# ScalarE's state rates and the loads of small parameters and first step weights, moved behind the first images

### What is the reference?

```
r = silu(xn @ W_spa.T + b_spa)            # 1024 x 1024, one row per channel
r = silu(einsum('bcs,oc->bos', r, W_res)) # 128 x 128 over the channels
x = x + silu(s + r)                       # s: the result of the two blocks
```

### Which lines change?

Two things move in the program; no operation is added or left out in the source.

The issue of `w_x`, of the ten small parameters (`load_parameters`) and of the nine first step weights (`load_weights`) leaves the place ahead of SyncE's image loop. The parameters are issued in the pass b = 1, behind `load_image(3)`, and the weights in the pass b = 2, behind `load_image(4)`. Within each group the order is kept.

On ScalarE, the wait for `s_small`, the exponential and the multiplication by -1 move from ahead of `normalise(0)` to behind the loop over the images, ahead of the wait for the last stores.

```
--- before.py
+++ after.py
@@ -413,6 +413,25 @@
                             sp.wait_ge(s_pt, b - 1)
                         sp.dma_start(xin[b % 2], x_in[b]).then_inc(s_px[b % 2], 16)
 
+                def load_parameters():
+                    load_x(0)
+                    for m in range(2):
+                        with nc.allow_non_contiguous_dma(reason="small parameters, one to a partition"):
+                            for to, of in ((conv_w[:, m], w[m]["convw"].rearrange("(k p) o t -> p k (o t)", p=P)),
+                                           (conv_b[:, m], w[m]["convb"].rearrange("(k p) -> p k", p=P)),
+                                           (dt_b[:, m], w[m]["bdt"].rearrange("(k p) -> p k", p=P)),
+                                           (rate[:, m], w[m]["Alog"].rearrange("(k p) t -> p k t", p=P)),
+                                           (skip[:, m], w[m]["D"].rearrange("(k p) -> p k", p=P))):
+                                sp.dma_start(to, of).then_inc(s_small, 16)
+
+                def load_weights():
+                    for n in range(WIN):
+                        load_in(n)
+                    for c in range(WOUT):
+                        load_out(c)
+                    load_dt(0)
+                    load_dt(1)
+
                 load_image(0)
                 load_image(1)
                 for n in range(2):
@@ -421,23 +440,12 @@
                 sp.dma_start(b_spa, a["b_spa"].rearrange("(o n) -> o n", o=1)).then_inc(s_pw, 16)
                 sp.dma_start(w_res, a["w_resT"]).then_inc(s_pw, 16)
                 sp.dma_start(w_mid[:], a["w_midT"]).then_inc(s_pw, 16)
-                load_x(0)
-                for m in range(2):
-                    with nc.allow_non_contiguous_dma(reason="small parameters, one to a partition"):
-                        for to, of in ((conv_w[:, m], w[m]["convw"].rearrange("(k p) o t -> p k (o t)", p=P)),
-                                       (conv_b[:, m], w[m]["convb"].rearrange("(k p) -> p k", p=P)),
-                                       (dt_b[:, m], w[m]["bdt"].rearrange("(k p) -> p k", p=P)),
-                                       (rate[:, m], w[m]["Alog"].rearrange("(k p) t -> p k t", p=P)),
-                                       (skip[:, m], w[m]["D"].rearrange("(k p) -> p k", p=P))):
-                            sp.dma_start(to, of).then_inc(s_small, 16)
-                for n in range(WIN):
-                    load_in(n)
-                for c in range(WOUT):
-                    load_out(c)
-                load_dt(0)
-                load_dt(1)
                 for b in range(B):
                     load_image(b + 2)
+                    if b == 1:
+                        load_parameters()
+                    if b == 2:
+                        load_weights()
                     if b % 4 == 3:
                         sp.wait_ge(s_xs, b + 1)
                         sp.dma_start(xt_d[b // 4], xT[:, b // 4 % 2]).then_inc(s_xst[b // 4 % 2], 16)
@@ -806,10 +814,6 @@
                         s_.wait_ge(s_rs, n - B + 1)
                         s_.activation(xo[n % 2], xo[n % 2], ACT.Silu).then_inc(s_v, 1)
 
-                s_.wait_ge(s_small, 160)
-                s_.activation(rate[:], rate[:], ACT.Exp).then_inc(s_rate, 1)
-                s_.wait_ge(s_rate, 1)
-                s_.mul(rate[:], rate[:], -1.0).then_inc(s_rate, 1)
                 s_.wait_ge(s_const, 2)
                 normalise(0)
                 normalise(1)
@@ -822,6 +826,10 @@
                     if b >= 2:
                         s_.wait_ge(s_rst[b % 2], 16 * (b // 2))
                     s_.activation(r2[b % 2], in_ps[:].rearrange("p h n -> p (h n)"), ACT.Silu).then_inc(s_r2, 1)
+                s_.wait_ge(s_small, 160)
+                s_.activation(rate[:], rate[:], ACT.Exp).then_inc(s_rate, 1)
+                s_.wait_ge(s_rate, 1)
+                s_.mul(rate[:], rate[:], -1.0).then_inc(s_rate, 1)
                 for x in range(2):
                     s_.wait_ge(s_rst[x], 16 * B // 2)
                 for t in range(STEPS):
```

### What does the profiler show before the change?

How to read it: one execution, slowest core, us unless ns; L and a number is a source line. 1 busy time by engine, 2 the same in 40 slices (tenths; PEclk the granted TensorE clock), 3 DMA queues, 4 the chain that set the end, 5 groups by cost and what they waited for, 6 DMA issues and landing times. The chain is left out here.

```text
span 4398.5 us, 30087 instructions
## 1 busy us (share of the span) xinstructions
PE 2938.8 (67%) x9220; PEld 1502.9 (34%) x9220; DVE 2992.7 (68%) x4591; ACT 1543.2 (35%) x2215; POOL 1333.3 (30%) x1388
## 2 busy tenths in 40 slices
PE   4888899799999998999656334544554553554019
PEld 1333344344444443433226222322222232232019
DVE  6999858787888786986754545654654664565465
ACT  1222225444444454445434123323322322332117
POOL 0000000000000000000002477777777777777600
PEclk8888899899999999999875567766776776777559
DMA  4111322364645454645757311111111111111237
GB/s 144 58 58 53 127 94 81 107 189 131 183 140 177 145 170 144 188 135 177 251 192 219 58 27 49 42 37 44 46 37 44 46 37 37 34 18 17 23 127 287
DMA packets 342679, 458.36 MB, mean 104 GB/s; under 512 B 83156, under 2 KB 257110, under 8 KB 333688
## 3 DMA queue, kind: packets, MB, share of 16 engines
q1 hardware_dynamic: 296760, 416.46, 29.2%
q0 software_dynamic: 45760, 40.00, 5.7%
HBM read 342.80 MB, written 113.51 MB: 104 GB/s over the span
## 5 line engine op out<-in xcount | busy, mean ns | idle before, releaser
L1449 POOL DMA_INDIRECT got<-scratch_tab,src_at x1280 | 1223.1, 956 | 390.1 <-issue 378.5
L587 PE MATMUL in_ps<-xT,w_in 128*128 128x512 f32 x2048 | 936.7, 610 | 4.4 <-issue 4.4
L1396 PE MATMUL hid_ps<-tokens,w 128*128 128x512 f32 x512 | 316.6, 751 | 862.1 <-ACT hid L1615 841.8
L546 POOL MEMSET w_in<- 1x128 int32 x1 | 0.2, 195 | 2064.2 <-PE in_ps L587 2064.2
L587 PEld LDWEIGHTS in_ps<-xT,w_in 128*128 128x128 f32 x2048 | 393.9, 196 | 484.4 <-issue 484.4
L604 PE MATMUL out_ps<-w_out,act 128*128 128x512 f32 x1024 | 472.9, 608 | 68.1 <-issue 35.9
L899 DVE TENSOR_TENSOR keys<-keys 128x1024 f32<-128x1024 f32 x380 | 464.2, 1222 | 10.7 <-ACT keys L713 9.5
L900 DVE TENSOR_TENSOR keys<-keys 128x1024 f32<-128x1024 f32 x380 | 464.0, 1221 | 0.0
L1544 DVE TENSOR_TENSOR hold<-by_value,is_loop 128x256 f32<-128x256 f32 x20 | 8.5, 426 | 631.1 <-ACT by_value L1626 631.1
L1396 PEld LDWEIGHTS hid_ps<-tokens,w 128*128 128x128 f32 x512 | 108.8, 236 | 956.6 <-ACT hid L1615 851.7
L1626 ACT ACTIVATE by_value<-got 128x1536 f32<-128x1536 f32 x20 | 80.6, 4028 | 771.6 <-DMA got<-scratch_tab,src_at 771.6
(11 more groups left out here) (267 smaller groups left out, 4078.0 us busy)
## 6 DMA issues: line engine op xcount, KB each, us to landing
w_out<-in_m_WoutT SPq DMA_DIRECT2D x256, 512.0 KB, 4.6
w_in<-in_m_WinT SPq DMA_DIRECT2D x128, 512.0 KB, 4.0
scratch_y<-ys SPq DMA_DIRECT2D x25, 1024.0 KB, 4.0
got<-scratch_tab,src_at POOLq DMA_INDIRECT x1280
xT<-scratch_xt SPq DMA_DIRECT2D x8, 2048.0 KB, 10.0
scratch_sz<-zst SPq DMA_DIRECT2D x64, 256.0 KB, 5.3
gz<-scratch_sz SPq DMA_DIRECT2D x64, 256.0 KB, 5.0
tokens<-scratch_y SPq DMA_DIRECT2D x16, 1024.0 KB, 9.3
```

The costliest lines, as they stand in the source:

```text
L587: last = t_.matmul(in_ps[:, z, :], w_in[:, n % WIN, k, :], xT[:, s % 2, k, :], start=(k == 0), stop=(k == KC - 1))
L1396: last = t.matmul(hid_ps[:, f], w1[:, e, f * P:(f + 1) * P], tokens[:, g * QW:(g + 1) * QW], start=True, stop=True)
L1449: g.indirect_dma_start(got[:, y, t, :], None, tab_d[:, :], bass.IndirectOffsetOnAxis(ap=src_at[:, y, t:t + 1], axis=0))\
```

### How fast was the old version?

| what | value |
|---|---|
| median of three runs | 4398.14 us |
| the profiled execution, its own time | 4400.41 us |
| its span in the trace | 4398.5 us |
| busy: PE / DVE / ACT / POOL | 2938.8 / 2992.7 / 1543.2 / 1333.3 us |
| granted TensorE clock, mean | 0.81 |
| HBM read / written | 342.80 / 113.51 MB |

### What happened to the run time?

The kernel now needs 0.61% less time.

The changed kernel takes 4371.29 us (median of four runs, 4369.79 to 4374.28), beside 4397.2 us for the kernel before (four runs, 4394.29 to 4399.58). The ratio is 0.9939, 95% interval 0.9925 to 0.9953: 27 us faster, between 21 and 33 (the two medians are 25.9 us apart). The forecast was 28.25 us, and 4369.9 us for the time.

A forecast was written before the change was run, and what follows sets the result against it. VectorE was taken to pace the images after waiting 28.7 us for ScalarE's square root, held by the small loads. Gain 28.25 us, nothing added: 4398.14 - 28.25 = 4369.9 us, range 4358 to 4386.

The forecast's parts named there:

- VectorE's hole in front of L889: VectorE's 28.7 us wait for ScalarE's square root of image 0, forecast to fall to 0.45 us: gain 28.25 us.
- ScalarE's first table load ends at 0.74 + 1.28 = 2.02 us and is then one for the square root: At the kernel's start: the square root's table is loaded by 2.02 us, long before image 0's statistics at 8.79 us.
- Nothing is lost there: Moved weights and parameters: first read where the steps begin, at 455 us, hundreds of microseconds after landing; no cost.
- the covers: SyncE's moved issues: 43 us to spare before the first result store, 17 us before the second; no cost.
- the bound of 8.3: Small packets beside VectorE's key operations: zero cost taken, at most 8.3 us if VectorE stood still throughout.
- The covers held as read: Behind the images, 1.80 us of rate operations fit ScalarE's 12.03 us wait; a 1.28 us table load fits 1.57 us idle.
- TensorE as the pace: Rival for the image stage: TensorE paces, so only its 15.7 us gain counts, 4382.4 us; chance 0.05.
- The gain absorbed whole: Rival: a later stage keeps its place in time, or the compiled program keeps rate operations first; 4398 us, chance 0.05.
- The fallen clock: Rival: TensorE's clock falls to its lower level in the image stage, 14.7 us more per image, 4576 us; chance 0.06.
- A lower clock in the same stretch: Sign that the prediction is wrong: a lower granted clock in the same stretches as before; no size given.

The follow-up runs named there:

- rate_only: Kernel before with only the rate operations moved behind the images, all loads left in place: 4372.18 us, ratio 0.9945.
- wait_kept: Rate operations moved behind the images and loads as before, but the wait for the small loads kept ahead of the first square root: 4395.70 us, ratio 0.9995 to before.
- spa_late: Changed kernel with parameters and first weights issued ahead of w_spa, so TensorE's first multiplications start late: 4370.72 us, ratio 0.9942 to before.
- small_last: Kernel before with the nine first weight loads (3.5 MB) issued ahead of the ten small loads: 4409.60 us, ratio 1.0031.
- table_early: Changed kernel plus one square root of a constant on ScalarE ahead of image 0's: 4371.89 us, ratio 0.9944 to before.
- loads_only: Loads moved (parameters behind image 2, weights behind image 4), rate operations left ahead of the first square root: 4398.20 us, ratio 1.0004 to before.
- head_short: Changed kernel plus the early constant square root, edges issued ahead of image 1, image 1's statistics behind the third key operation: 4368.28 us, ratio 0.9943 to before.

### Why was the prediction right?

**The wait.** It put the gain at VectorE's hole in front of L889 and took the rest of the kernel as a chain that follows. rate_only and wait_kept show the first: the gain comes with the operations alone and goes with their wait alone. spa_late shows that the chain hangs on VectorE and not on TensorE, and small_last that a delay at its head reaches the end, whole or for the most part.

**The size.** 28.25 us was forecast for the first key operation and 26.78 came. The step that failed is "ScalarE's first table load ends at 0.74 + 1.28 = 2.02 us and is then one for the square root". The load ran behind the statistics instead, so VectorE waited 1.78 us and not 0.45: 1.33 of the 1.47 missing. The other 0.14 is image 0, whose statistics ended at 8.93 and not 8.79. table_early puts the load back and finds 17.93.

**The loads.** "Nothing is lost there" held: image 4, the weights and the second store follow without a wait for each other, and in rate_only nothing that the intervals can tell is won there either. These issues came 2 to 3 us later than forecast, well inside the covers: the stores at 79.01 and 105.07 instead of 77.1 and 103.2, the last issue at 88.5 instead of 85.5. The small packets beside the key operations cost the zero that was taken, not the bound of 8.3: from the first key operation to the predicated copy it is 53.05 - 19.29 = 33.76 us, and 33.75 in the kernel before.

**The rate operations.** The covers held as read: 12.99 us behind the first table load, and 0.28 us left of the second.

**Passing through.** The gain can be followed from place to place in the two profiles: to the start of the first projection (the first multiplications with `w_in`) and to the end of the last one, seen by the GpSimd instruction that waits for it. The first row is one of the timeline; the second gives the shortest, middle and longest time of an instruction in ns, and its first and last start. The kernel before:

```profile
474.92 11.96 PE L587 MATMUL in_ps<-xT,w_in 128*128 128x512 f32 x24 [4.44 <-issue]
...
L546 POOL MEMSET w_in<- x1: 195/195/195, 2066.6 to 2066.6; 1x128 int32 x1
```

The changed kernel:

```profile
447.94 12.93 PE L595 MATMUL in_ps<-xT,w_in 128*128 128x512 f32 x24 [6.24 <-issue]
...
L554 POOL MEMSET w_in<- x1: 194/194/194, 2041.5 to 2041.5; 1x128 int32 x1
```

The first place is 27.0 us earlier, the second 25.1, and the span is 4398.5 - 4370.6 = 27.9 us shorter. The steps between the two places took 1591.7 us in the kernel before and 1593.6 in the changed one. In six of the seven experiments they took 1591.0 to 1591.6 us, whether the images began early or late, and in small_last 1587.8. So the shift passes the steps to within 0.7 us in those six, and 1.9 us of the gain and 3.9 us of the delay of small_last go missing there in one profile each; what took them was not tried. What lies behind the steps took between 2324.7 us (loads_only) and 2333.4 (wait_kept) in the nine profiles, in no order that follows the edits. With that spread, the times cannot tell a microsecond or two at the start, and the 1.1 us between 26.8 and 27.9 need no explanation of their own.

**The rivals.** TensorE as the pace fell by spa_late. The gain absorbed whole fell by the result itself, and by small_last for a delay; the rate operations run at 444.07, so the compiled program did not keep them first. The fallen clock fell by the trace: the mean granted clock is 0.808 before and after, 0.85 through the images in both, and the image stores keep their distance, as shown above. A lower clock in the same stretch, which the prediction had named as a sign, did appear in two short ones: 0.84 instead of 0.87 in the image shown above, and 0.76 instead of 0.88 in the 29 us from the end of the images (444 to 473 us, before 471 to 500). There the 24 multiplications of the first projection took 12.93 us instead of 11.96, and in rate_only 13.35 with steps no longer than before; what lowers the clock there was not tried.

### What carries over to other kernels?

Look at what stands first in an engine's stream: an operation whose result is wanted 400 us later can hold everything behind it for the slowest load that it waits for. Here that cost some 27 of 4397 us. Moving the operation was enough; moving the loads without it gained nothing, so find out which of the two the pace-setting engine is waiting for before reordering transfers. And read a gain at the engine that sets the pace: TensorE started 15.5 us earlier here, and in spa_late, where it started 4 us later than before, the gain was the same.

### What was not expected of the hardware?

A table load isn't always early. In the kernel before, in front of an exponential with a single wait, it ran at 0.74 us, long before the wait was over. In the changed kernel, in front of a square root with two waits, it ran at 9.01, released by one of them (8.96 in wait_kept, while the square root itself waited for another until 35.05). A cheap square root with a single wait, put ahead, brought it back to 0.75. That the number of waits decides is read from these cases; no run tried it by itself.

The predicated copy of 4096 columns on VectorE took 5.01 to 5.09 us in the five kernels where TensorE was multiplying beside it (the changed kernel, rate_only, spa_late, table_early, head_short) and 4.68 us in the four where TensorE was idle (before, loads_only, wait_kept, small_last). The row of the kernel before, whose TensorE ends its multiplications at 78.84:

```profile
79.82 4.68 DVE L1044 COPY_PREDICATED keys<-keys,xT 128x4096 f32<-128x4096 int32 x1
```

The first key operation took 2.29 us either way, beside a busy TensorE in the kernel before and beside an idle one in the changed kernel. Why the copy differs was not tried.
